# Layernorms of three groups of an expert pass moved into the token rounds of the landmark attention, its route in two parts

## The chip, the cores and the metric

The kernel runs on one core of a Trainium2 chip. The metric is the device time of one launch in microseconds (us), the median of several runs. The core has five engines with an instruction queue each: TensorE (PE, with its weight loads as PEld), VectorE (DVE), ScalarE (ACT), GpSimd (POOL) and SyncE (SP), which issues DMAs. They meet through semaphores only: an instruction raises one, another engine's queue waits for a value of it, and everything behind a waiting instruction in that queue waits too.

## The reference

`x` has four sequences of 512 tokens with 128 values each (2048 rows). Six residual layers follow one another; `ln` is a layernorm over the 128 values:

```python
x = x + 0.5 * ffn_a(ln(x))      # 8 experts, all computed, weights by a route
x = x + attn_landmark(ln(x))    # 16 heads of 8, 64 landmarks
x = x + 0.5 * ffn_a(ln(x))      # the second pass, which the change is about
x = x + 0.5 * ffn_b(ln(x))      # 32 experts, top 4, and a shared expert
x = x + attn_window(ln(x))
x = x + 0.5 * ffn_b(ln(x))
```

In `ffn_a` every token goes through all eight experts, `e_out = (silu(x Wg) * (x Wu)) Wd`, and the results are summed with weights from the route:

```python
inh = sigmoid(x @ Wr / temperature)
dist = |inh - 1/e|
w = exp(-dist / 0.1) * in_zone(inh)
# where no expert is in the zone: the two best of exp(-dist / 0.3), normalised
w = w / w.sum()
```

## The kernel before

All of `x` stays on the chip as 16 tiles of 128 tokens (`NT`), in four groups of four tiles (`NG`, `GW` = 512 columns). Each layer function writes out one instruction list per engine, in an order fixed by hand; what stands at which step is held in small tables such as `statistics_at = {1: 3}` (at step 1, group 3).

**Layernorm** (`Norm`, L185). Per group: `statistics` on VectorE (L193 to L198), `power` on GpSimd (L204, variance to the power of -0.5), `normalise` on VectorE (L211, four instructions), `transposes` on TensorE into bank 6 (L219), `copy` on ScalarE from bank 6 to `xnT` (L224). For the matmuls of three products the normalised input is split in a high part (`x_high`, by ScalarE for group 0 at L1107, else by VectorE at L1160) and a low part (`x_low`, GpSimd, L1071).

**Landmark attention** (`attn0`, L1313). It ends in token rounds, `for n in range(NT + 4)`, a pipeline over the 16 tiles. In round `n` TensorE does `scores1(n)` (L1809), `transpose1(n-1)` (L1818), `values1(n-2)` (L1827), `transpose_sv(n-3)` (L1834, bank 6) and `output(n-4)` (L1840). VectorE does `softmax1(n)` (L1649, L1650, twice each), `divide1(n-2)` (L1658, L1659) and `residual(n-4)` (L1665), which finishes a tile of `x`. ScalarE does `exp1(n)` (L1500, twice), `evict1(n-1)` (L1507, twice) and `evict_sv(n-3)` (L1514, bank 6). GpSimd splits the weights of the routed layer ahead of this.

**Second expert pass** (`ffn0` with `srt`, L1008). 32 steps of (group, expert), then 16 of a shared expert. At step `s` TensorE issues `gate_up(s + 1)` (L397 to L399 twice) and then `down(s)` (L1252); ScalarE `Silu(s)` (L1134) and `scale(s - 1)` (L1126), which multiplies by the route's weight table `wtab`; VectorE `hidden(s)` (L1167, the product into `hT`); GpSimd (steps 0 to 11) and later VectorE the sum into `x` (L1052). `down(s)` waits for `scale(s - 2)`, `Silu(s)` stands behind `scale(s - 2)` in ScalarE's queue. Experts 0 to 3 stay on the chip from the first pass; 4 to 7 are loaded again when the last residual is done (`SP.wait_ge(*updated[-1])`), and split at `weights_at`. Ahead of step 0 stand ten warming matmuls of `keep_busy(5)` (L172; two matmuls each), the layernorms of groups 0 and 1, and the first logits.

**Route.** `FFN0.logits` (L278) writes bank 7, `route(n)` on VectorE reads it (L305), ScalarE does three activations (`scalar_route`, L287 to L291), and VectorE goes on in pieces named powers, cubes (L309 to L317), zone, best (L319 to L328), two (L331 to L335), weights (L337 to L341, which end `wtab`). Before, the route runs in three parts: group 0, group 1, groups 2 and 3.

**The routed layer's sorting** overlaps the pass: its pieces for group `g` run at steps after `8 * (g + 1)` (`SOON`, `SPREAD`): for group 0 variance at step 8, normalise at 9, and the row numbers (L501) at step 14. GpSimd then issues 16 indirect writes per group (`pool_dispatch`, L446), and the layernorm power of the next group after the first 6, 4 or 3 of them.

Of the kernel before, what the change touches and what calls it, by code (L numbers as in the profile page):

```python
# [11 lines left out]
ALU = mybir.AluOpType  # L12
# [20 lines left out]
def build(nc, a, out):  # L33
# [8 lines left out]
    with ExitStack() as ctx:  # L42
# [223 lines left out]
        class FFN0:  # L266

            E = 8
            PARTS = ((0, 1), (1, 2), (2, NG))

            @staticmethod
            def logits(g, norm):

                PE.wait_ge(*norm.ready(g))
                if g in (1, 2):
                    PE.wait_ge(*route_exp_in(g))
# [5 lines left out]
            def scalar_route(n):  # L282

                lo, hi = FFN0.PARTS[n]
# [9 lines left out]
            def route(n):  # L294

                lo, hi = FFN0.PARTS[n]
# [7 lines left out]
                DVE.wait_ge(*logits_done(hi))  # L304
# [703 lines left out]
        def ffn0(updated, outer, norm, srt=None, following=None):  # L1008


            first = not x_high_ready.base
            inner = outer.enter_context(ExitStack())
            name = "01"[not first]
            experts = kept + [Expert(f"{n}_{name}", inner) for n in range(4, 12 if srt else 8)]
# [52 lines left out]
            def pool_engine():  # L1067
# [5 lines left out]
                norm.power(0)  # L1073
                norm.power(1)
                low(0)
                if first:
                    low_part(fresh[0], 0)
                    low_part(fresh[1], 1)
                if first:
                    low_part(fresh[2], 2)  # L1080
                    low_part(fresh[3], 3)
                else:
                    norm.power(2)
# [18 lines left out]
            def scalar_engine():  # L1102
                if first:
                    SCL.activation(primed[:, :], off_center[:, :], ACT.Silu)
                norm.copy(0)
                SCL.wait_ge(*norm.ready(0))
                SCL.copy(x_high[:, 0:GW], xnT[:, 0:GW]).then_inc(*x_high_ready.inc)  # L1107
                if first:
                    high_part(fresh[0], 0)
                    high_part(fresh[1], 1)  # L1110
                FFN0.scalar_route(0)
                norm.copy(1)
                if first:
                    high_part(fresh[2], 2)
                    high_part(fresh[3], 3)

                def scale(s):
                    g, e = divmod(s, rows)
                    if s in (0, rows, 2 * rows):
                        SCL.wait_ge(*wtab_ready(g + 1))  # L1120
# [8 lines left out]
                for s in range(steps):  # L1129
# [21 lines left out]
                    if s in scalar_route_at:  # L1151
                        FFN0.scalar_route(scalar_route_at[s])
# [3 lines left out]
            def vector_engine():  # L1156
# [12 lines left out]
                norm.statistics(0, updated[0])  # L1169
                norm.statistics(1, updated[1])  # L1170
                norm.normalise(0)
                if first:
                    DVE.wait_ge(*route_loaded(2))
                    DV(DVE.reciprocal(temp[:, 0:1], temp[:, 0:1]))
                norm.normalise(1)
                routes = [FFN0.route(n) for n in range(3)]
                assert next(routes[0]) == "read"
                if not first:
                    norm.statistics(2, updated[2])
                for piece in ("powers", "cubes"):  # L1180
# [1063 lines left out]
```

## Time and profile before

| | |
|---|---|
| median of 3 runs | 920.32 us (917.62 to 921.49) |
| profiled execution | 922.24 us |
| span of its instructions | 921.0 us |
| TensorE, busy share | 82% |
| VectorE / ScalarE / GpSimd | 59% / 47% / 54% |
| chain that ended last | TensorE 44%, GpSimd 18%, VectorE 16% |
| granted TensorE clock, mean | 0.928 |
| token rounds of the landmark attention | 251.6 to 333.1 us |
| second expert pass up to the last indirect write | 333.1 to 494.4 us |

Times in the rows are microseconds from the start of the span. A row of the timeline has start, duration, engine, line and operation, what is written from what, its shape and count, and in brackets how long the engine stood idle before it and whose instruction ended that. A count above one means merged instructions of the same kind, and the duration then runs from the first to the last.

### The profile page before, as it was taken

To read this page: it belongs to the slowest core of one execution; us is meant where nothing else is said; L and a number is where in the kernel's file an instruction comes from. 1 tells how busy PE (TensorE), PEld (TensorE's weight loads), DVE (VectorE), ACT (ScalarE), POOL (GpSimd) and SP (SyncE) were. 2 spreads that over 40 slices of the span, in tenths; PEclk is the share of its full clock that TensorE was granted. 3 is DMA by queue.
4 is the path that set the end of the run, shared out by engine and by line. 5 is a ranking of instruction groups with operands and counts; after the bars stand their busy time and mean duration, and the time that the engine had idled before them with its cause. 6 is when DMAs were issued, how large, how long until landed. Compare 5 with 4: busy or idle time off the path is not lost.

```text
span 921.0 us, 18707 instructions
## 1 busy us (share of the span) xinstructions
PE 757.0 (82%) x6380; PEld 618.2 (67%) x6380; DVE 546.9 (59%) x1659; ACT 430.3 (47%) x1105; POOL 495.3 (54%) x488
## 2 busy tenths in 40 slices
PE   7889979889999998888999789927888997789800
PEld 6778746579967776767777678824666786678700
DVE  5975575668577758878774344413877753344405
ACT  3657655656145545555522556630544323466600
POOL 4745540026282024656673677775347773677773
PEclk9999989999899989899999999977988999999955
DMA  9999999910050050001113544315001113344316
GB/s 222 216 210 216 216 216 214 208 28 4 6 172 9 1 144 17 2 32 38 45 57 77 143 111 127 109 52 206 1 26 58 54 57 100 97 123 122 88 51 233
DMA packets 125756, 94.65 MB, mean 103 GB/s; under 512 B 10624, under 2 KB 116480, under 8 KB 125664
## 3 DMA queue, kind: packets, MB, share of 16 engines
q1 hardware_dynamic: 113472, 71.19, 32.6%
q0 software_dynamic: 10176, 21.65, 6.9%
q8 instruction: 53, 0.87, 0.4%
q10 hardware_dynamic: 2016, 0.63, 0.3%
q14 instruction: 39, 0.32, 0.1%
HBM read 34.05 MB, written 59.38 MB: 101 GB/s over the span
## 4 chain that ended last, share of the span: by engine, by line
PE 44%; POOL 18%; DVE 16%; issue 10%; ACT 7%; DMA 4%; SPq 0%; ACTq 0%; POOLq 0%; DVEq 0%
POOL sorted_rows L446 11%; POOL expert_rows L708 5%; PE banks L1780 5%; PE banks L1252 4%; PE banks L856 3%; PE banks L1827 3%; PE banks L1809 3%; DVE h L819 2%; PE banks L864 2%; PE banks L858 2%; PE banks L857 2%; ACT sg L746 2%; PE banks L397 2%; PE banks L398 2%; PE banks L399 2%
## 5 line engine op out<-in xcount | busy, mean ns | idle before, releaser
L708 POOL DMA_INDIRECT expert_rows<-y,goal x190 | 181.9, 958 | 89.8 <-issue 52.9
L446 POOL DMA_INDIRECT sorted_rows<-rows_x,row_of x128 | 127.4, 995 | 68.1 <-issue 37.2
L1126 ACT ACTIVATE ys<-banks,wtab 128x128 f32<-128x128 f32 x256 | 73.3, 371 | 62.9 <-PE banks L1252 52.2
L819 DVE TENSOR_TENSOR h<-sg,banks 128x512 f32<-128x512 f32 (+1 forms) x50 | 33.3, 667 | 95.9 <-ACT sg L746 94.3
L397 PE MATMUL banks<-x_high,w_high 128*128 128x512 f32 x192 | 86.0, 448 | 0.4 <-POOL w_low L1005 0.4
L1052 POOL TENSOR_TENSOR x<-ys,x 128x512 f32<-128x512 f32 x44 | 56.8, 1292 | 53.0 <-ACT ys L1126 52.5
L1252 PE MATMUL banks<-w,hT 128*128 128x128 f32 x512 | 73.4, 288 | 11.9 <-DVE hT L1167 11.7
L1252 PEld LDWEIGHTS banks<-w,hT 128*128 128x128 f32 x512 | 67.0, 198 | 21.2 <-DVE hT L1167 18.6
L399 PE MATMUL banks<-x_high,w_low 128*128 128x512 f32 x192 | 77.7, 404 | 0.0
L398 PE MATMUL banks<-x_low,w_high 128*128 128x512 f32 x192 | 77.4, 403 | 0.0
L856 PE MATMUL banks<-routed_high,t_high 128*128 x192 | 60.0, 313 | 20.5 <-DVE t_low L800 11.5
L204 POOL TENSOR_TENSOR rstd<-rstd,mhalf 128x4 f32<-128x4 f32 x24 | 25.6, 1065 | 75.3 <-DVE rstd L198 75.0
L1167 DVE TENSOR_TENSOR hT<-sg,banks 128x512 f32<-128x512 f32 x64 | 43.8, 684 | 28.4 <-ACT sg L1134 26.4
L1412 POOL TENSOR_TENSOR routed_down<-E1T 128x512 f32<-128x512 f32 x10 | 12.8, 1309 | 86.5 <-ACT E1T L1494 86.5
L760 ACT ACTIVATE y<-banks,part 128x128 f32<-128x128 f32 x176 | 50.3, 369 | 19.0 <-PE banks L870 9.9
L856 PEld LDWEIGHTS banks<-routed_high,t_high 128*128 128x128 f32 x192 | 36.9, 192 | 31.0 <-issue 30.9
L172 PE MATMUL banks<-wqkv,ident 128*128 128x384 f32 x82 | 38.1, 622 | 23.3 <-DMA expert_rows<-y,goal 16.2
L857 PE MATMUL banks<-routed_low,t_high 128*128 x192 | 55.1, 287 | 0.0
L858 PE MATMUL banks<-routed_high,t_low 128*128 x192 | 55.0, 286 | 0.0
L870 PE MATMUL banks<-routed_down,hT 128*128 x384 | 52.3, 279 | 1.8 <-ACT hT L752 1.5
L746 ACT ACTIVATE sg<-banks 128x512 f32<-128x512 f32 x46 | 27.5, 598 | 52.1 <-PE banks L858 52.1
L870 PEld LDWEIGHTS banks<-routed_down,hT 128*128 128x128 f32 x384 | 47.7, 194 | 2.6 <-issue 2.6
(305 smaller groups left out, 1885.4 us busy)
## 6 DMA issues: line engine op xcount, KB each, us to landing
sorted_rows<-zeros SPq DMA_DIRECT2D x32, 1120.0 KB, 17.5
tile<-sorted_rows SPq DMA_DIRECT2D x192, 70.0 KB, 2.0
routed_low<-in_ffn_w SPq DMA_DIRECT2D x8, 512.0 KB, 3.8
w<-in_ffn_w SPq DMA_DIRECT2D x20, 192.0 KB, 3.7
expert_rows<-y,goal POOLq DMA_INDIRECT x190, 2.2
routed_down<-in_ffn_w SPq DMA_DIRECT2D x8, 256.0 KB, 5.1
sorted_rows<-rows_x,row_of POOLq DMA_INDIRECT x128
xnT<-expert_rows SPq DMA_DIRECT2D x2, 1024.0 KB, 5.6
```

The costliest lines, as they stand in the source:

```text
L397: PE.matmul(ps, expert.high[:, n, :], x_high[:, cols], start=True, stop=False)
L398: PE.matmul(ps, expert.high[:, n, :], x_low[:, cols], start=False, stop=False)
L399: return PE.matmul(ps, expert.low[:, n, :], x_high[:, cols], start=False, stop=True)
L446: POOL.indirect_dma_start(sorted_rows, bass.IndirectOffsetOnAxis(self.row_of[:, g, i:i + 1], 0), rows_x[:, 4 * g + i % 4, :], None).then_i ...
L708: POOL.indirect_dma_start(expert_rows, bass.IndirectOffsetOnAxis(goal[:, 4 * q + i:4 * q + i + 1], 0), y[q % 6][:, i * P:(i + 1) * P], Non ...
L856: PE.matmul(ps, t_high[q % 2][:, rows], routed.high[:, w, :].rearrange("p o c -> p (o c)"), start=True, stop=False)
L857: PE.matmul(ps, t_high[q % 2][:, rows], routed.low[:, w, :].rearrange("p o c -> p (o c)"), start=False, stop=False)
L858: last = PE.matmul(ps, t_low[q % 2][:, rows], routed.high[:, w, :].rearrange("p o c -> p (o c)"), start=False, stop=True)
L870: last = PE.matmul(bank_of_y(q, i), hT[q % 2][:, i * P:(i + 1) * P], routed.down[:, w, :].rearrange("p o c -> p (o c)"), start=True, stop= ...
L1052: engine.tensor_tensor(xg, ys[s % 2][:, :].rearrange("p (j d) -> p j d", d=D), xg, ALU.add).then_inc(*added.inc)
L1126: last = SCL.mul(ys[s % 2][:, j * P:(j + 1) * P], bank[4 + s % 2][:, j * P:(j + 1) * P], wtab[:, t, e:e + 1])
L1252: last = PE.matmul(bank[4 + s % 2][:, j * P:(j + 1) * P], hT[s % 2][:, j * P:(j + 1) * P], experts[s % rows].w[:, 2, :], start=True, stop= ...
```

## The change

In the second expert pass, the layernorms of groups 0, 1 and 2 are made in `attn0`, which now gets the pass's `Norm` as `following`. In the token rounds VectorE makes their statistics in rounds 7, 11 and 15, and normalises in rounds 9, 13 and 17; TensorE transposes in rounds 10, 14 and 18, between `scores1` and `transpose1`, and waits for ScalarE's copy ahead of `transpose_sv`, since both use bank 6. ScalarE copies in the same rounds behind `exp1`, and splits group 0 in round 12. GpSimd makes the three powers and the low part of group 0 after its weights.

The pass itself then starts with `gate_up(0)`: the warming matmuls, transposes and first logits ahead of it are gone. Logits of groups 0 to 2 follow behind `gate_up(0)`, once the last residual is done. Only group 3 is normalised in the pass (statistics first of all, normalise at step 2, logits at step 5). The route has two parts, group 0 and groups 1 to 3; the first is read when all three groups' logits are there, and its weights are due at step 1, those of the second at step 8. The first pass keeps its order. The steps of splits, low parts, weights and scalar route move as the tables show.

```diff
-            PARTS = ((0, 1), (1, 2), (2, NG))
+            PARTS = {True: ((0, 1), (1, 2), (2, NG)), False: ((0, 1), (1, NG))}
...
-            statistics_at = {2: 2, 4: 3} if first else {1: 3}
+            statistics_at = {2: 2, 4: 3} if first else {}
             power_at = {2: 2, 4: 3} if first else {0: 3}
-            normalise_at = {6: 2, 8: 3} if first else {2: 2, 3: 3}
-            transposes_at = {7: 2, 9: 3} if first else {3: 2, 4: 3}
-            copy_at = {8: 2, 10: 3} if first else {4: 2, 5: 3}
-            split_at = {3: 1, 9: 2, 11: 3} if first else {1: 1, 5: 2, 6: 3}
-            low_at = {4: 1, 9: 2, 11: 3} if first else {2: 1, 5: 2, 6: 3}
-            logits_at = {1: 1, 9: 2, 11: 3} if first else {1: 1, 5: 2, 6: 3}
-            scalar_route_at = {3: 1, 11: 2} if first else {2: 1, 7: 2}
-            weights_at = {1: (4, 5), 2: (6, 7)} if first else {0: (0, 1), 1: (2, 3), 6: (4, 5), 7: (6, 7)}
+            normalise_at = {6: 2, 8: 3} if first else {2: 3}
+            transposes_at = {7: 2, 9: 3} if first else {3: 3}
+            copy_at = {8: 2, 10: 3} if first else {4: 3}
+            split_at = {3: 1, 9: 2, 11: 3} if first else {2: 1, 4: 2, 6: 3}
+            low_at = {4: 1, 9: 2, 11: 3} if first else {4: 1, 6: 2, 8: 3}
+            logits_at = {1: (1, 1), 9: (2, 2), 11: (3, 0)} if first else {5: (3, 1)}
+            scalar_route_at = {3: 1, 11: 2} if first else {0: 0, 5: 1}
+            weights_at = {1: (4, 5), 2: (6, 7)} if first else {1: (0, 1), 2: (2, 3), 6: (4, 5), 7: (6, 7)}
...
                 if not first:
-                    routed_at = {0: ((0, "zone"), (0, "best"), (0, "two")), 1: ((0, "weights"),), 2: ((1, "read"),), 3: ((1, "powers"),),
-                                 4: ((1, "cubes"), (1, "zone")), 5: ((1, "best"),), 6: ((1, "two"),), 7: ((1, "weights"), (2, "read")),
-                                 8: ((2, "powers"), (2, "cubes")), 9: ((2, "zone"),), 10: ((2, "best"), (2, "two")), 11: ((2, "weights"),)}
+                    routed_at = {0: ((0, "powers"), (0, "cubes"), (0, "zone")), 1: ((0, "best"), (0, "two"), (0, "weights")),
+                                 5: ((1, "read"),), 6: ((1, "powers"), (1, "cubes")), 7: ((1, "zone"), (1, "best")),
+                                 8: ((1, "two"), (1, "weights"))}
...
                 else:
-                    keep_busy(5, bank[5])
-                norm.transposes(0)
...
+                    gate_up(0)
+                    PE.wait_ge(*updated[-1])
+                    for g in range(NG - 1):
+                        FFN0.logits(g, norm)
...
+            AHEAD = NG - 1
+            NEXT_STATISTICS = {TB * g + 7: g for g in range(AHEAD)}
+            NEXT_TRANSPOSED = {TB * g + 10: g for g in range(AHEAD)}
...
+                following.power(0)
+                following.power(1)
+                POOL.wait_ge(*x_high_ready(1))
+                POOL.tensor_tensor(x_low[:, 0:GW], xnT[:, 0:GW], x_high[:, 0:GW], ALU.subtract).then_inc(*x_low_ready.inc)
+                following.power(2)
...
                 for n in range(NT + 3):
                     if n < NT:
                         exp1(n)
+                    if n in NEXT_TRANSPOSED:
+                        following.copy(NEXT_TRANSPOSED[n])
+                    if n == 12:
+                        SCL.copy(x_high[:, 0:GW], xnT[:, 0:GW]).then_inc(*x_high_ready.inc)
                     if 0 < n <= NT:
                         evict1(n - 1)
...
                     if n > 3:
                         residual(n - 4)
+                    if n in NEXT_STATISTICS:
+                        following.statistics(NEXT_STATISTICS[n], res_done(n - 3))
+                    if n - 2 in NEXT_STATISTICS:
+                        following.normalise(NEXT_STATISTICS[n - 2])
...
                         scores1(n)
+                    if n in NEXT_TRANSPOSED:
+                        PE.wait_ge(*svT_ready(n - 3))
+                        following.transposes(NEXT_TRANSPOSED[n])
                     if 0 < n <= NT:
                         transpose1(n - 1)
                     if 1 < n <= NT + 1:
                         values1(n - 2)
+                    if n in NEXT_TRANSPOSED:
+                        PE.wait_ge(*following.ready(NEXT_TRANSPOSED[n]))
                     if 2 < n <= NT + 2:
                         transpose_sv(n - 3)
```

## Rows read from the trace of the kernel before

**Rows 1.** The chain of waits, from 395 us on: start us, us, what.

```profile
399.43 1.20 POOL sorted_rows L446
...
494.38 2.27 DMA sorted_rows<-rows_x,row_of
```

**Rows 2.** Busy time by stretch (token rounds): us, busy us and instructions of each engine, clock, DMA.

```profile
251.60:324.00 72.40, 71.66 (x445) 53.77 (x445) 52.32 (x102) 35.82 (x73) 26.75 (x16) 0.97 0.19 59
```

**Rows 3.** The timeline of VectorE: start, us, instruction, idle before and releaser in brackets.

```profile
408.52 1.28 DVE L211 TENSOR_SCALAR rows_x<-x,mv,rstd 128x128 f32<-128x128 f32 x4 [3.56 <-POOL rstd L204]
```

**Rows 4.** The timeline, one of the token rounds.

```profile
295.92 1.88 PE L1809 MATMUL banks<-KB,qT 128*128 128x512 f32 x4
...
296.99 0.69 DVE L1649 TENSOR_REDUCE m<-banks 128x8 f32<-128x512 f32 x1 [0.46 <-PE banks L1809]
...
299.76 0.63 ACT L1500 ACTIVATE routed_down<-routed_down 128x512 f32<-128x512 f32 x1 [0.70 <-DVE routed_down L1650]
...
300.59 0.59 PE L1809 MATMUL banks<-KB,qT 128*128 128x512 f32 x1
```

**Rows 5.** The timeline, end of the token rounds.

```profile
330.33 0.28 DVE L1665 TENSOR_TENSOR x<-banks,x 128x128 f32<-128x128 f32 x1
...
330.46 0.33 PE L1834 MATMUL banks<-ident,sv 128*128 128x128 f32 x1 [0.30 <-DVE sv L1659]
...
331.99 0.77 PE L1840 MATMUL banks<-wproj,svT 128*128 128x128 f32 x2 [0.47 <-DVE x L1665]
...
332.80 0.29 DVE L1665 TENSOR_TENSOR x<-banks,x 128x128 f32<-128x128 f32 x1 [0.95 <-PE banks L1840]
```

**Rows 6.** The timeline, start of the second expert pass.

```profile
332.55 5.86 PE L172 MATMUL banks<-wqkv,ident 128*128 128x384 f32 x10
...
335.79 2.36 DVE L211 TENSOR_SCALAR rows_x<-x,mv,rstd 128x128 f32<-128x128 f32 x8
...
338.89 0.59 ACT L224 COPY xnT<-banks 128x512 f32<-128x512 f32 x1 [7.79 <-PE banks L219]
...
339.52 1.06 PE L278 MATMUL banks<-Wr,xnT 128*128 128x8 f32 x8 [0.23 <-ACT xnT L224]
...
342.18 0.17 DVE L309 TENSOR_SCALAR r_home<-r_home 128x32 f32<-128x32 f32 x1
...
348.93 0.19 DVE L341 TENSOR_TENSOR wtab<-r_home,red_a 128x32 f32<-128x32 f32 x1
```

**Rows 7.** The timeline of VectorE: the product `hidden` of steps 2, 10 and 14.

```profile
350.82 0.69 DVE L1167 TENSOR_TENSOR hT<-sg,banks 128x512 f32<-128x512 f32 x1
...
382.62 0.68 DVE L1167 TENSOR_TENSOR hT<-sg,banks 128x512 f32<-128x512 f32 x1
...
394.87 0.68 DVE L1167 TENSOR_TENSOR hT<-sg,banks 128x512 f32<-128x512 f32 x1
```

**Rows 8.** The timeline of TensorE around 380 us.

```profile
380.19 2.08 PE L1252 MATMUL banks<-w,hT 128*128 128x128 f32 x8 [3.71 <-DVE hT L1167]
381.92 0.77 PE L397 MATMUL banks<-x_high,w_high 128*128 128x512 f32 x1
...
385.40 1.06 PE L1252 MATMUL banks<-w,hT 128*128 128x128 f32 x8
```

**Rows 9.** The timeline of VectorE between steps 2 and 11.

```profile
351.58 2.94 DVE L211 TENSOR_SCALAR rows_x<-x,mv,rstd 128x128 f32<-128x128 f32 x4
...
373.79 0.89 DVE L309 TENSOR_SCALAR r_home<-r_home 128x64 f32<-128x64 f32 x1
...
378.02 0.87 DVE L193 BATCH_NORM_STATS2 stats<-x 128x6 f32<-128x128 f32 x4
...
380.05 0.21 DVE L319 TENSOR_REDUCE red_a<-r_home 128x8 f32<-128x64 f32 x1
...
381.05 1.65 DVE L211 TENSOR_SCALAR rows_x<-x,mv,rstd 128x128 f32<-128x128 f32 x4
...
387.60 0.22 DVE L341 TENSOR_TENSOR wtab<-r_home,red_a 128x64 f32<-128x64 f32 x1
```

More of the change, by code:

```diff
@@ L293, in route @@
             @staticmethod
-            def route(n):
-                lo, hi = FFN0.PARTS[n]
+            def route(n, parts, made):
+                lo, hi = parts[n]
                 ids, N = slice(4 * lo, 4 * hi), 4 * (hi - lo)
@@ L1013, in ffn0 @@
             name = "01"[not first]
+            parts = FFN0.PARTS[first]
+            made = [hi for lo, hi in parts] if first else [NG - 1, NG]
             experts = kept + [Expert(f"{n}_{name}", inner) for n in range(4, 12 if srt else 8)]
@@ L1071, in low @@
                     POOL.tensor_tensor(x_low[:, cols], xnT[:, cols], x_high[:, cols], ALU.subtract).then_inc(*x_low_ready.inc)
-                norm.power(0)
-                norm.power(1)
-                low(0)
                 if first:
[L1077 to L1083, printed above, removed]
+                    norm.power(0)
+                    norm.power(1)
+                    low(0)
+                    for i in range(4):
+                        low_part(fresh[i], i)
                 for s in range(POOL_ADDS):
@@ L1118, in scale @@
                     g, e = divmod(s, rows)
-                    if s in (0, rows, 2 * rows):
+                    if s in range(0, rows * len(parts), rows):
                         SCL.wait_ge(*wtab_ready(g + 1))
@@ L1167, in hidden @@
                     DVE.tensor_tensor(hT[s % 2][:, :], sg[s % 2][:, :], bank[2 + s % 2][:, :], ALU.mult).then_inc(*hidden_done.inc)
-                norm.statistics(0, updated[0])
-                norm.statistics(1, updated[1])
-                norm.normalise(0)
+                routes = [FFN0.route(n, parts, made[n]) for n in range(len(parts))]
                 if first:
+                    norm.statistics(0, updated[0])
+                    norm.statistics(1, updated[1])
+                    norm.normalise(0)
                     DVE.wait_ge(*route_loaded(2))
                     DV(DVE.reciprocal(temp[:, 0:1], temp[:, 0:1]))
[L1175 to L1180, printed above, removed]
-                    assert next(routes[0]) == piece
+                    norm.normalise(1)
+                    for piece in ("read", "powers", "cubes"):
+                        assert next(routes[0]) == piece
+                else:
+                    norm.statistics(NG - 1, updated[NG - 1])
+                    assert next(routes[0]) == "read"
                 routed_at = {0: ((0, "zone"), (0, "best"), (0, "two")), 1: ((0, "weights"),), 3: ((1, "read"),),
@@ L1296, in ffn0 @@
                 srt.tiles()
-            stage_ends(2 * NG if srt else NG, steps, fresh_loads, 3 + (NG if srt else 0), 9 + (NG if srt else 0))
+            stage_ends(2 * NG if srt else NG, steps, fresh_loads, len(parts) + (NG if srt else 0), 3 * len(parts) + (NG if srt else 0))
             x_low_ready.ends(NG)
-            wtab_ready.ends(3)
+            wtab_ready.ends(len(parts))
             scaled_done.ends(STEPS)
```

53 lines of the change are left out of this document (26 added, 27 removed).

## The prediction

> **What bounds the kernel now.** I read the chain of waits first, because the change can only count where that chain runs through it. Over the second pass of the first expert layer the chain ends on GpSimd: 64 indirect writes (16 for each token group) that start at 399.4 us and run to 494.4 us [rows 1]. Three waits for later groups lie inside those 95 us, but each hangs on the writes themselves: the layernorm power of group 1 is queued on GpSimd behind six writes, and VectorE stood idle 3.56 us for it [rows 3]. So whatever happens between the token rounds and 399.4 us reaches the end only as a shift of the first write, and that write waits for one thing, the row numbers of group 0, made by VectorE at step 14 of the expert pass (`"rows"`, `s = 14`). My question is when step 14 comes.
>
> Two stretches lie ahead of it. In the token rounds TensorE is the bound: 71.66 us busy in 72.40 us at a granted clock of 0.97 [rows 2]. In the expert steps nobody is busy throughout; each step is a ring TensorE, ScalarE, VectorE, TensorE, and the longest link of the step sets its pace.
>
> **The token rounds: a loss.** A round lasts 4.67 us (score matmuls at 295.92 and at 300.59), without a gap on TensorE; VectorE has 0.46 us idle ahead of its maximum, and ScalarE's second exponential begins at 299.76, 3.84 us into the round [rows 4]. Three things come in per group.
> - Statistics (four bn_stats of 0.87 us [rows 9], with the two steps behind them some 1.45 us, an estimate) in rounds 7, 11, 15. They make VectorE late by 1.0 us; its idle time and the wait ahead of its division take that back within the next round, and no TensorE wait comes nearer than that. The powers run on GpSimd, busy 26.75 of the 72.40 us with sixteen instructions [rows 2], all ahead of the first power. Cost: nothing, and 1.0 us each if the idle time were gone.
> - Normalise in rounds 9, 13: eight took 2.36 us [rows 6], so four take 1.18, and the next maximum is 0.7 to 0.8 us late.
> - Rounds 10, 14: TensorE has four transposes more (0.45 us), and must then wait until ScalarE has copied bank 6 before `transpose_sv`. ScalarE reaches that copy only after its second exponential: 3.84 + 0.76 late + 0.63 + a copy of 0.59 [rows 6] = 5.8 us into the round, while TensorE stands there at 4.75 us (0.37 us ahead of the round's end, plus its transposes). Stall 0.95 us, together 1.4 us a round, 2.8 us for two. With the copy wholly hidden it would be 0.9 in all, with late VectorE not caught up 4.
> - Group 2 lands in the tail (round 18), where nothing covers it. Now `transpose_sv` of the last tile runs at 330.46, right behind the residual at 330.33 [rows 5]. After: that residual, four normalisations (to 331.8), four transposes at the lower clock (332.7), copy (333.35), only then `transpose_sv`, 2.9 us later; the last projection and residual (331.99, 332.80) follow it. Group 0's split on ScalarE (round 12) has more than 0.5 us of slack.
>
> The rounds end 5.7 us later: last residual at 338.8 in place of 333.1. Bounds 3 and 8.
>
> **The start of the expert pass.** What goes: the ten warming matmuls of 5.86 us, two layernorms in a row, transposes, copy, split (332.55 to about 341.5), and a table load on the path [rows 6]. `gate_up(0)` follows the last projection at 338.5. What the warming did goes too: it raised the clock. At the lower level (1.2 GHz) one `down` took 1.73 us, from 380.19 to 381.92, against half that at 2.4 GHz (2.08 against 1.06 as durations), and six `gate_up` matmuls with four transposes 3.5 us; the level lasted 5.2 us after a TensorE idle time of 3.71 us [rows 8]. In the tail TensorE is mostly idle, so I take the lower level for the first 5 us: `gate_up(0)` 2.6 us to 341.1, then three groups of logits (1.06 us each with latency at the higher level [rows 6]; 1.6, 1.2, 0.8 as the clock rises) to 344.7, since part 0 may only be read when all three are in. At the higher level they would end at 342.3. Read and three activations 1.2 us: 345.9. From its first VectorE operation to the weight table part 0 took 342.18 to 349.12, with two products inside [rows 6]; without them 5.5 us, and now one lies inside. So the first weight table comes at 351.8, **2.6 us later** than now: the saved start has been spent by the tail and by the logits.
>
> ScalarE's `scale(0)` waits for that table, and `Silu(2)` is queued behind it, so `hidden(2)` moves from 350.82 [rows 7] to 353.5. TensorE has done `gate_up(3)` by 351.2 and idles 3 us there; as the nearest case is the 3.71 us above [rows 8], I take the lower clock again.
>
> **Steps 2 to 10, link by link** (times between one `hidden` and the next):
> - 2 to 3: product 0.6, normalise of group 3, split 0.45: 3.0. Beside GpSimd's adds such a normalise took 2.94, later 1.65 us, alone 1.18 [rows 6, 9]; 1.9 taken.
> - 3 to 4: 2.0, 4 to 5: 3.0, TensorE with part of it at the lower clock.
> - 5 to 6: 4.6, a new series: `down(4)` 0.85, `gate_up(6)` 1.4, logits 0.8, read 0.3, three activations 0.95 and only then `Silu(6)` 0.5, as `scalar_route(1)` stands ahead of it.
> - 6 to 7: product 0.6, powers and cubes of twelve tiles 3.2, split 0.45: 4.2. For eight tiles they took 4.2 us under GpSimd's adds (373.79 to 378.02) [rows 9], alone about 2; bounds 2 and 6.3.
> - 7 to 9: zone, best, two, weights. For eight tiles 380.05 to 387.8, less two products and a normalise of 1.65 [rows 9], is 4.8 us; twelve tiles lie between 4.8 and 7.2, 6.0 taken. With two products and the statistics of 1.45: 8.7.
> - 9 to 10: the power on GpSimd and a normalise, 2.4.
>
> Sum 27.9 us, so `hidden(10)` at 381.4; now it is at 382.62, 31.8 us after `hidden(2)` [rows 7]. What makes this shorter: statistics and normalise of group 2, one whole part of the route with its small instructions, and step 4, which is free. From 10 to 14 the order is the same but for two route pieces; now 12.25 us [rows 7], and by the same links 12.4, as the transposes of the routed layer start when they did and the matmuls of step 9 to 11 run at the lower clock as now. `hidden(14)` at 393.8 in place of 394.87: **1.1 us earlier**. No DMA is moved; the weight loads on SyncE's queue start 5.7 us later and are wanted 7 us after that.
>
> **How the numbers follow.** The profiled execution took 922.24 us, 1.9 above the median of 920.32; I set the shift on the median: 920.3 - 1.1 = 919.2, said as **919.0 us**. Within 0.5% (4.6 us) is about what a measurement of this kernel can't tell from no change.
>
> **Rivals.**
> - *The clock holds* (chance 0.25). If the 3 us and the later 2.3 us idle times don't drop the clock, links 3 to 5 lose 2.0 us and those behind step 9 about 2.3 us: hidden(14) is 5.4 us early, 915 us. For it: both idle times are shorter than the 3.71 us that lay ahead of the lower clock now [rows 8]; against: that is the nearest row there is.
> - *GpSimd holds VectorE up, slower* (0.15). Between steps 5 and 9 GpSimd has four adds, two low parts of x and four of weights, back to back, exactly where the twelve-tile route runs. If the twelve-tile operations pay what the powers of eight tiles paid (4.2 against 2), powers cost 6.3 in place of 3.2, the ten operations of two and weights 5.2 in place of 2.5, the normalise 2.9 in place of 1.9: 6.8 us more, so 5.7 us slower than now, 926. It is slower than before once these pieces lose more than 1.1 us against my links. For it: 2.94 against 1.18 [rows 6, 9]; against: zone to weights of eight tiles kept to 4.8 us [rows 9].
> - *Nothing arrives* (0.1). Should the first write be held by something else, say GpSimd's own adds 8 to 11 behind the power, the time stays within 1 us of 920. Against: these adds end at about 391.
>
> My forecast has 0.5. The Trainium skill bears on the second rival (SBUF — State Buffer, Who interferes with whom): VectorE and GpSimd share one pair of ports as an exclusive lock, and tensor_scalar in its two-port mode is among those that block fully. By that rule alone the second rival's 926 us is the time, where the rows that my sum goes by leave 919.
>
> Faster by over 0.5% gets 0.25 (the first rival and the low end of the round cost), slower 0.15, within 0.5% 0.60. Range 911.5 to 926: the first rival together with 3 us of cheaper rounds, and the second.
>
> **What would show it.** In the profile after: scores of rounds 10 and 14 to 11 and 15 at 6.1 us in place of 4.67, with a TensorE wait for ScalarE's copy; last residual 5 to 6 us later; `gate_up(0)` right behind the last projection at the lower clock; weight table of part 0 some 2.6 us later; steps 5 to 9 at 4 to 5 us, VectorE the engine waited for; the first write near 398 and the stretch from it to the last still 95 us. I am wrong if that stretch changes, if the rounds keep 4.67 us, or if the steps behind 2 run at TensorE's pace of 2.4 us.

## The result and the profile after

The median went from 920.32 us (917.62 to 921.49, ten runs) to **928.34 us** (926.21 to 932.83, ten runs): ratio 1.0100, 95% interval 1.0082 to 1.0118. This ratio and those below are of mean times; the two medians alone give 1.0087. The profiled execution took 926.71 us (span 925.5, mean granted clock 0.922) where that of before took 922.24 (921.0, 0.928). The profiles are therefore 4.5 us apart and the medians 8.0; both differences come back below.

The chain of waits after, from 400 us on (start us, us, what):

```profile
404.13 1.20 POOL sorted_rows L446
...
499.05 2.27 DMA sorted_rows<-rows_x,row_of
```

Against [rows 1] both ends have moved by the same 4.7 us: 95 us lie between them before and after, so the loss is made ahead of the first write. The timeline of round 10, which takes in a layernorm, from its scores to those of round 11, and below them the scores of round 15:

```profile
295.57 1.88 PE L1825 MATMUL banks<-KB,qT 128*128 128x512 f32 x4
...
297.30 0.63 PE L219 MATMUL banks<-ident,rows_x 128*128 128x128 f32 x4
...
299.88 0.63 ACT L1508 ACTIVATE routed_down<-routed_down 128x512 f32<-128x512 f32 x1 [0.70 <-DVE routed_down L1662]
300.42 0.57 ACT L224 COPY xnT<-banks 128x512 f32<-128x512 f32 x1
...
301.04 0.33 PE L1850 MATMUL banks<-ident,sv 128*128 128x128 f32 x1 [0.54 <-ACT xnT L224]
...
301.43 1.88 PE L1825 MATMUL banks<-KB,qT 128*128 128x512 f32 x4
...
321.51 1.88 PE L1825 MATMUL banks<-KB,qT 128*128 128x512 f32 x4
```

The round takes 5.86 us in place of 4.67 [rows 4]: TensorE makes four transposes more and stands for 0.54 us until ScalarE, behind its second exponential, has copied bank 6. The tail of the rounds after:

```profile
330.12 2.77 PE L1843 MATMUL banks<-WB,E1T 128*128 128x18 f32 x16 [0.39 <-DVE sv L1671]
...
333.64 0.29 DVE L1677 TENSOR_TENSOR x<-banks,x 128x128 f32<-128x128 f32 x1
333.85 1.11 DVE L211 TENSOR_SCALAR rows_x<-x,mv,rstd 128x128 f32<-128x128 f32 x4
335.06 1.08 PE L219 MATMUL banks<-ident,rows_x 128*128 128x128 f32 x4 [1.46 <-issue]
336.18 0.58 ACT L224 COPY xnT<-banks 128x512 f32<-128x512 f32 x1 [2.70 <-PE banks L219]
336.81 0.48 PE L1850 MATMUL banks<-ident,sv 128*128 128x128 f32 x1 [0.68 <-ACT xnT L224]
...
339.00 0.29 DVE L1677 TENSOR_TENSOR x<-banks,x 128x128 f32<-128x128 f32 x1 [0.95 <-PE banks L1856]
```

Normalise, transposes and copy of group 2 run one after another, and the last tile's transpose waits for them, where it ran right behind the residual before [rows 5]. The last residual comes at 339.00 in place of 332.80, **6.2 us later**. The start of the expert pass, and the products `hidden` of steps 2 and 14:

```profile
338.61 0.77 PE L397 MATMUL banks<-x_high,w_high 128*128 128x512 f32 x1
...
341.29 2.74 PE L278 MATMUL banks<-Wr,xnT 128*128 128x8 f32 x24
...
350.92 0.19 DVE L341 TENSOR_TENSOR wtab<-r_home,red_a 128x32 f32<-128x32 f32 x1
...
352.81 0.69 DVE L1163 TENSOR_TENSOR hT<-sg,banks 128x512 f32<-128x512 f32 x1 [1.69 <-ACT sg L1130]
...
399.57 0.68 DVE L1163 TENSOR_TENSOR hT<-sg,banks 128x512 f32<-128x512 f32 x1
```

The first weight table is 2.0 us later than before [rows 6], so 4.2 of the 6.2 us have been regained there. `hidden(2)` is 2.0 us late and `hidden(14)` 4.7 us [rows 7]: the expert steps, which were to gain, lose 2.7 us. They lose it in two links. The first, VectorE from `hidden(6)` to `hidden(7)` with powers and cubes of the twelve-tile part between, and GpSimd over the same stretch and over the second link:

```profile
365.63 0.69 DVE L1163 TENSOR_TENSOR hT<-sg,banks 128x512 f32<-128x512 f32 x1 [1.56 <-ACT sg L1130]
...
367.33 1.41 DVE L312 SCALAR_TENSOR_TENSOR r_home<-r_home 128x96 f32<-128x96 f32 x1
...
370.17 1.20 DVE L316 TENSOR_TENSOR r_home<-r_home 128x96 f32<-128x96 f32 x1
371.40 1.20 DVE L317 TENSOR_TENSOR r_home<-r_home 128x96 f32<-128x96 f32 x1
372.64 0.83 DVE L1156 CAST x_high<-xnT 128x512 fp32r<-128x512 f32 x1
373.39 0.68 DVE L1163 TENSOR_TENSOR hT<-sg,banks 128x512 f32<-128x512 f32 x1
...
382.58 0.69 DVE L1163 TENSOR_TENSOR hT<-sg,banks 128x512 f32<-128x512 f32 x1
383.77 4.01 DVE L211 TENSOR_SCALAR rows_x<-x,mv,rstd 128x128 f32<-128x128 f32 x4 [0.51 <-POOL rstd L204]
387.71 1.27 DVE L1163 TENSOR_TENSOR hT<-sg,banks 128x512 f32<-128x512 f32 x2
```

```profile
367.32 1.30 POOL L1055 TENSOR_TENSOR x<-ys,x 128x512 f32<-128x512 f32 x1 [2.02 <-ACT ys L1122]
368.57 1.44 POOL L1005 TENSOR_TENSOR w_low<-w,w_high 128x256 fp32r<-128x256 f32 x2
369.98 1.28 POOL L1055 TENSOR_TENSOR x<-ys,x 128x512 f32<-128x512 f32 x1
371.21 1.27 POOL L1074 TENSOR_TENSOR x_low<-xnT,x_high 128x512 fp32r<-128x512 f32 x1
372.45 1.60 POOL L1005 TENSOR_TENSOR w_low<-w,w_high 128x256 fp32r<-128x256 f32 x2
...
383.71 1.28 POOL L1055 TENSOR_TENSOR x<-ys,x 128x512 f32<-128x512 f32 x1
384.95 1.28 POOL L1074 TENSOR_TENSOR x_low<-xnT,x_high 128x512 fp32r<-128x512 f32 x1
386.19 1.26 POOL L1055 TENSOR_TENSOR x<-ys,x 128x512 f32<-128x512 f32 x1
```

Read the ends. GpSimd's sum ends at 368.62 and VectorE's L312 at 368.74; the next sum at 371.26 and L316 at 371.37; the low part at 372.48 and L317 at 372.60. GpSimd works without a gap from 367.32 to 374.05, and from L312 on each VectorE instruction up to L317 lasts until one of GpSimd's has ended, whatever its own size. Powers and cubes take 6.4 us (366.24 to 372.64). TensorE waits 5.19 us for the product and then works at the lower clock (granted 0.52 from 374 to 379 us):

```profile
374.12 2.07 PE L1248 MATMUL banks<-w,hT 128*128 128x128 f32 x8 [5.19 <-DVE hT L1163]
```

The second link is the sorting's normalise, 4.01 us beside three GpSimd instructions in a row; before it took 1.65 [rows 9], beside a single sum (380.58 to 381.84). In between the pass runs about as foreseen.

### The profile page after: what moved, and what is told of

Its sections match the earlier page's. It is cut to its first block, busy times and chain, and to the rows that moved or that the text cites. A ratio compares the mean times of both kernels' runs of the same rounds, so it can differ in the third digit from the quotient of the medians.

```text
span 925.5 us, 18640 instructions
## 1 busy us (share of the span) xinstructions
PE 756.3 (82%) x6360; PEld 617.1 (67%) x6360; DVE 547.4 (59%) x1637; ACT 428.7 (46%) x1103; POOL 495.1 (53%) x488
## 4 chain that ended last, share of the span: by engine, by line
PE 39%; POOL 21%; DVE 18%; issue 12%; ACT 6%; DMA 3%; SPq 0%; ACTq 0%; POOLq 0%; DVEq 0%
POOL sorted_rows L446 11%; POOL expert_rows L708 8%; PE banks L1796 5%; PE banks L1248 3%; PE banks L856 3%; PE banks L1843 3%; PE banks L1825 2%; PE banks L858 2%; PE banks L857 2%; PE banks L399 2%; PE banks L397 2%; PE banks L398 2%; DVE hT L1163 2%; DVE h L819 2%; PE banks L864 2%
## 5 line engine op out<-in xcount | busy, mean ns | idle before, releaser
L446 POOL DMA_INDIRECT sorted_rows<-rows_x,row_of x128 | 127.4, 995 | 66.6 <-issue 37.2
L746 ACT ACTIVATE sg<-banks 128x512 f32<-128x512 f32 x46 | 27.5, 598 | 52.6 <-PE banks L858 52.6
L172 PE MATMUL banks<-wqkv,ident 128*128 128x384 f32 x72 | 32.2, 602 | 23.1 <-DMA expert_rows<-y,goal 16.6
```

Source lines behind the costliest of these rows:

```text
L446: POOL.indirect_dma_start(sorted_rows, bass.IndirectOffsetOnAxis(self.row_of[:, g, i:i + 1], 0), rows_x[:, 4 * g + i % 4, :], None).then_i ...
```

## The experiments

Four theories. **G**: GpSimd's instructions hold VectorE's up in links 6 to 7 and 9 to 10. **S**: a part of twelve tiles is simply long. **R**: what is lost ahead of the last residual reaches the end. **C**: without the warming matmuls TensorE starts the pass at 1.2 GHz, and the executions differ in when it rises. Each ratio is against the kernel before on the same chip.

**The changed kernel again.**

> The changed kernel itself, beside the runs below, so that each of them is compared with it on the same chip. All theories: about 928 us, 8 us above the kernel before; the first indirect write 4 to 5 us later than before, the powers and cubes of the twelve-tile part 6.4 us, the sorting's normalise at step 9 4.0 us. If the profiled execution shows only 4.5 us of the 8 again, the rest lies outside the stretch that was changed.

929.11 us, ratio 1.0063 (1.0029 to 1.0098, four runs). This time the profiled execution took 929.08 us, and TensorE shows where it differs from the first:

```profile
342.09 5.12 PE L278 MATMUL banks<-Wr,xnT 128*128 128x8 f32 x24
```

The same 24 matmuls of the logits take 5.12 us in place of 2.74. The last residual is 0.8 us later than in the first profile, the first weight table 3.2 (354.10), the first write 2.45 (406.58). The links 6 to 7 and 9 to 10 are 7.18 and 5.15 us, long again.

**Low parts early** (G against S): the weights of the four shared experts and x_low of groups 1 and 2 reach GpSimd one to three steps sooner.

```diff
-            split_at = {3: 1, 9: 2, 11: 3} if first else {2: 1, 4: 2, 6: 3}
-            low_at = {4: 1, 9: 2, 11: 3} if first else {4: 1, 6: 2, 8: 3}
+            split_at = {3: 1, 9: 2, 11: 3} if first else {2: 1, 3: 2, 6: 3}
+            low_at = {4: 1, 9: 2, 11: 3} if first else {3: 1, 4: 2, 8: 3}
...
-            weights_at = {1: (4, 5), 2: (6, 7)} if first else {1: (0, 1), 2: (2, 3), 6: (4, 5), 7: (6, 7)}
+            weights_at = {1: (4, 5), 2: (6, 7)} if first else {1: (0, 1), 2: (2, 3), 3: (4, 5), 4: (6, 7)}
```

> The splits of the four shared experts' weights go from steps 6 and 7 to steps 3 and 4, the low parts of groups 1 and 2 from behind the sums 4 and 6 to behind 3 and 4, so that GpSimd has only its sums while VectorE does the powers and cubes of twelve tiles. Theory G (GpSimd's instructions hold VectorE's): powers and cubes fall from 6.4 us to 2 to 3.5, TensorE's idle time ahead of down(7) from 5.2 us to under 2.5, the first write comes 3 to 4 us earlier, time 924 to 925. Theory S (the twelve-tile part is simply long, a series of small instructions): powers and cubes stay above 5 us, time 928. Theory R (the loss is made in the token rounds and the tail, and everything behind only carries it): no change, 928.

926.06 us, ratio 1.0045 (1.0002 to 1.0089): by time alone it can't be told from the changed kernel beside it (1.0063). By the trace link 6 to 7 is 5.58 us in place of 7.76, with the same twelve tiles; link 9 to 10, which the edit doesn't touch, stays at 5.14. Powers and cubes took 4.6 us (364.93 to 369.53), not the 2 to 3.5 expected, and TensorE still waited 3.02 us for `hidden(7)`: an x_low and two sums ran beside them all the same.

**x_low of group 3 late** (the same for the other link).

```diff
-            low_at = {4: 1, 9: 2, 11: 3} if first else {4: 1, 6: 2, 8: 3}
+            low_at = {4: 1, 9: 2, 11: 3} if first else {4: 1, 6: 2, 10: 3}
```

> Only the low part of group 3 on GpSimd goes from behind the sum of step 8 to behind that of step 10, away from the sorting's normalise at step 9. Theory G: that normalise falls from 4.0 to 2.7 us (two sums remain beside it), the first write 1.3 us earlier, time 926.5 to 927. Theories S and R: nothing, 928.

926.69 us, ratio 1.0058 (1.0024 to 1.0092). Here the normalise takes 2.07 us in place of 4.01 (2.7 were expected) and link 9 to 10 3.19 in place of 5.13, while link 6 to 7 keeps 7.79. Each edit moves its own link by about 2 us and leaves the other.

**Both orders on GpSimd together**: the edit of the low parts early, with this line in its place.

```diff
-            low_at = {4: 1, 9: 2, 11: 3} if first else {4: 1, 6: 2, 8: 3}
+            low_at = {4: 1, 9: 2, 11: 3} if first else {3: 1, 4: 2, 10: 3}
```

> The two changes of order on GpSimd together and nothing else: low parts of the weights and of x one to three steps earlier (as in the run with early weights), x_low of group 3 at step 10 (as in the run with it alone). If GpSimd's instructions are what lengthens the two links, each link keeps its gain: hidden 6 to 7 near 5.6 us in place of 7.76 and hidden 9 to 10 near 3.2 in place of 5.13, the first write some 4 us earlier than in the changed kernel for the same last residual, time near 924.5. If the two gains are one and the same (the second link is long because the first one shifted GpSimd's sums), one of the links stays long and the time is that of either alone, near 926.5.

923.17 us (twelve runs), ratio **1.0042 (1.0026 to 1.0057)**, apart from the 1.0100 (1.0082 to 1.0118) of the first comparison, though not from the 1.0063 (1.0029 to 1.0098) of the four later runs of the changed kernel. VectorE's timeline of this kernel, link 6 to 7 and the sorting's normalise, then GpSimd beside them:

```profile
364.53 0.69 DVE L1163 TENSOR_TENSOR hT<-sg,banks 128x512 f32<-128x512 f32 x1 [1.56 <-ACT sg L1130]
...
367.34 0.26 DVE L312 SCALAR_TENSOR_TENSOR r_home<-r_home 128x96 f32<-128x96 f32 x1
...
367.81 1.32 DVE L315 TENSOR_TENSOR r_home<-r_home 128x96 f32<-128x96 f32 x1
369.16 0.26 DVE L316 TENSOR_TENSOR r_home<-r_home 128x96 f32<-128x96 f32 x1
369.46 0.26 DVE L317 TENSOR_TENSOR r_home<-r_home 128x96 f32<-128x96 f32 x1
...
370.09 0.68 DVE L1163 TENSOR_TENSOR hT<-sg,banks 128x512 f32<-128x512 f32 x1
...
380.47 2.06 DVE L211 TENSOR_SCALAR rows_x<-x,mv,rstd 128x128 f32<-128x128 f32 x4 [0.51 <-POOL rstd L204]
```

```profile
367.69 1.33 POOL L1055 TENSOR_TENSOR x<-ys,x 128x512 f32<-128x512 f32 x1 [0.45 <-ACT ys L1122]
...
380.40 1.27 POOL L1055 TENSOR_TENSOR x<-ys,x 128x512 f32<-128x512 f32 x1
```

The lines that took 1.41, 1.20 and 1.20 us take 0.26 each where no GpSimd instruction runs; L315, beside the sum of 367.69, takes 1.32. Powers and cubes are 4.6 us (365.13 to 369.72). Links 6 to 7 and 9 to 10 are 5.56 and 3.18 us; the two gains add up. G holds by the trace; the time agrees with it as far as the two figures for the changed kernel allow.

**The route in three parts again** (S).

```diff
-            PARTS = {True: ((0, 1), (1, 2), (2, NG)), False: ((0, 1), (1, NG))}
+            PARTS = {True: ((0, 1), (1, 2), (2, NG)), False: ((0, 1), (1, 2), (2, NG))}
...
+                                 3: ((1, "powers"), (1, "cubes"), (1, "zone")), 4: ((1, "best"), (1, "two"), (1, "weights")),
+                                 5: ((2, "read"),), 6: ((2, "powers"), (2, "cubes")), 7: ((2, "zone"), (2, "best")),
+                                 8: ((2, "two"), (2, "weights"))}
```

> The route is in three parts again, as before (group 0, group 1, groups 2 and 3); the layernorms stay in the token rounds. Part 1 is read at once, its powers to zone stand at step 3, the rest at step 4; the last part, now of eight tiles, keeps the steps of the twelve-tile part. Theory S (twelve tiles in one part are the loss): steps 6 to 9 lose 2 us or more, steps 3 and 4 gain 3 to 4, time 926 to 930. Theory G: the powers of eight tiles under the same GpSimd instructions stay at 5 to 6 us, so the last part saves under 1.5 us and part 1 costs 2 to 4 at steps 3 and 4, where GpSimd is busy as well: 929 to 932.

929.79 us, ratio 1.0084 (1.0055 to 1.0112). The part that runs at step 6 now has eight tiles, 64 columns in place of 96:

```profile
370.85 1.35 DVE L314 SCALAR_TENSOR_TENSOR r_home<-r_home 128x64 f32<-128x64 f32 x1
...
373.60 1.18 DVE L317 TENSOR_TENSOR r_home<-r_home 128x64 f32<-128x64 f32 x1
```

A third fewer columns, and the instructions beside GpSimd last as long; link 6 to 7 is 7.0 us. Powers and cubes take 5.05 us (369.73 to 374.78) in place of 6.4, as L312 ran before the first sum (370.59, 0.22 us). The time was expected at 929 to 932 by G and at 926 to 930 by S, so it does not decide; by these lines S falls: the length is GpSimd's, not the part's.

**ScalarE's copy between the two exponentials** (R, the stall of rounds 10 and 14).

```diff
                     for h in range(2):
+                        if h and t in NEXT_TRANSPOSED:
+                            following.copy(NEXT_TRANSPOSED[t])
                         SCL.wait_ge(*e1_in(2 * t + h + 1))
...
-                    if n in NEXT_TRANSPOSED:
+                    if n in NEXT_TRANSPOSED and n >= NT:
                         following.copy(NEXT_TRANSPOSED[n])
```

> ScalarE copies bank 6 in rounds 10 and 14 between its two exponentials in place of behind both. Theory R (TensorE's wait for that copy costs 0.95 us a round): rounds 10 and 14 take 5.1 us from scores to scores in place of 6.1, the last residual 1.9 us earlier, time 926 to 927. If the rounds stay at 6.1 us, what TensorE waits for is VectorE's late maximum, not the copy, and the time stays at 928 to 929.

930.62 us, ratio 1.0100 (1.0070 to 1.0131): no gain in the time. Rounds 10 and 14 shrink to 5.14 and 5.15 us, four transposes and no stall, and the last residual comes 2.0 us sooner (336.99). But in the profiled execution the logits took 5.12 us, the weight table came 14.35 us behind the residual in place of 11.92, and the first write lay only 1.9 us ahead (402.26). Alone this edit stays inconclusive.

**Group 2's transposes and copy behind the last projection** (R, the tail).

```diff
                         evict_sv(n - 3)
+                following.copy(AHEAD - 1)
...
-                    if n in NEXT_TRANSPOSED:
+                    if n in NEXT_TRANSPOSED and n < NT:
                         PE.wait_ge(*svT_ready(n - 3))
...
                         output(n - 4)
+                following.transposes(AHEAD - 1)
```

> Transposes and copy of group 2 go from round 18, ahead of the last transpose of the attention output, to behind the last projection. Theory R: the last residual comes 2.9 us earlier (336.1 in place of 339.0), the logits lose part of it to the transposes and the copy that now stand ahead of them, the first weight table 1.5 to 2.5 us earlier, time 925.5 to 927. Theory G: the start is earlier by as much, but steps 6 and 9 stay as long, so the first write moves with the start, the same 1.5 to 2.5 us; it tells whether a shift of the start arrives at the end. If it doesn't arrive (928), the pace of the later steps takes it.

926.06 us, ratio 1.0043 (1.0017 to 1.0069). From the scores of round 15 (322.28) to the last residual (336.92) it takes 14.64 us in place of 17.49, so the tail gives 2.85 us back, and the first write comes 2.6 us sooner (401.50). By the ratios it lies 2 us from the changed kernel on its own chip, inside the intervals.

**Both moves in the rounds together**: the last two edits, nothing else.

> The two changes in the token rounds together and nothing else: ScalarE's copy between the two exponentials, and group 2's transposes and copy behind the last projection; GpSimd's order as in the changed kernel. If the loss ahead of the last residual is what reaches the end, the residual lies at 334 to 335 in place of 339 and the time near 925. If the loss behind it is the whole of it (GpSimd's hold), what is won ahead is waited for behind and the time stays within 1 us of 928.5. With the run that has GpSimd's changes alone it also says whether the sum of the parts makes the 918.8 of the run with all: that wants about 4 to 5 us from each.

925.30 us (twelve runs), ratio **1.0046 (1.0025 to 1.0067)**. The last residual is at 334.16, 4.8 us sooner. The profiled execution was one with logits of 5.12 us (928.09 us). Against the 1.0100 of the first comparison R holds in the time with both edits: what is won ahead of the residual reaches the end. In this profile the first write (402.41) is 1.7 us earlier than in the first profile of the changed kernel and 4.2 earlier than in the second, whose logits were as slow; by the traces alone the share that arrives stays uncertain.

**All of it**: both orders on GpSimd and both moves in the rounds.

> The weights' splits early and the low parts out of the way (the low part of group 3 behind the sum of step 10), the copy between the exponentials, and group 2's transposes and copy behind the last projection, together. If the costs found so far add up (4 us for GpSimd, 1.9 for the copy, 2 for the tail), the first write comes 7 to 8 us earlier than in the changed kernel, at 396 to 398, and the time is 920 to 922, no slower than the kernel before. If one hides behind another, 924 to 926.

**918.77 us** (917.86 to 922.70, ten runs), ratio **0.9985 (0.9963 to 1.0008)**. In shares of the time before: the changed kernel +1.00%, with GpSimd's order +0.42, with the rounds' moves +0.46, with both -0.15. The two parts take off 0.58 and 0.54, together 1.12; measured together they take off 1.15, some 10 us. Two losses of about 5 us each that don't depend on one another. Each share is uncertain by some 0.2 points (2 us), and by the four runs of the changed kernel that gave 1.0063 the losses would be smaller; that they add up rests on the ten runs of the first comparison. The profile (VectorE's last residual, GpSimd's first write):

```profile
333.81 0.29 DVE L1678 TENSOR_TENSOR x<-banks,x 128x128 f32<-128x128 f32 x1 [0.95 <-PE banks L1857]
```

```profile
394.66 1.20 POOL L446 DMA_INDIRECT sorted_rows<-rows_x,row_of  x1 [8.13 <-DVE row_of L501]
```

The residual is 1.0 us later than before [rows 5] and the first write 4.8 us earlier [rows 1]: the saving of the change is there. The interval still touches no change, so nothing faster than the kernel before is shown.

**Warming matmuls in the tail** (C).

```diff
                         PE.wait_ge(*svT_ready(n - 3))
+                        if n > NT:
+                            keep_busy(5, bank[0])
                         following.transposes(NEXT_TRANSPOSED[n])
+                        if n > NT:
+                            keep_busy(2, bank[0])
```

> Fourteen matmuls of 384 columns, as the kernel before had ahead of its expert pass, are put back on TensorE in round 18, ten ahead of the transposes of group 2 and four behind them. Theory C (gate_up(0) and the three groups of logits run at the lower clock, in some executions to the end, since nothing warms TensorE any more): gate_up(0) and the logits take 1.4 + 2.4 us in place of 2.7 and 2.7 to 5.1, the first weight table comes 9 to 10 us behind the last residual in place of 11.9 to 14.3, and the time is 925 to 926 with a narrower spread. The ten ahead of the transposes take some 5 to 6 us at the lower clock and can push the last residual back by up to 4 us; then the gain is gone and the time is 928 to 930. Theories G and R expect no gain.

929.36 us (928.16 to 930.35, six runs), ratio 1.0095 (1.0066 to 1.0123). The logits:

```profile
343.63 2.74 PE L278 MATMUL banks<-Wr,xnT 128*128 128x8 f32 x24
```

`gate_up(0)` ran at 2.4 GHz (granted clock 1.00), the weight table came 10.84 us behind the residual in place of 11.92, but the residual itself 3.4 us later (342.44). In the sum nothing is gained: the clock can be had, for about as much as it gives.

**`gate_up(1)` ahead of the logits**, on the kernel with all changes (C, at no cost to the residual).

```diff
                     PE.wait_ge(*updated[-1])
+                    gate_up(1)
                     for g in range(NG - 1):
                         FFN0.logits(g, norm)
                 for s in range(steps):
-                    if s + 1 < steps:
+                    if s + 1 < steps and (first or s):
                         gate_up(s + 1)
...
```

> The run with all changes, and gate_up(1) issued ahead of the three groups of logits in place of behind them. If the low clock of the start comes from TensorE having too little to do between the last projection and step 1, these dense matmuls of 512 columns raise it before the logits, which then take 2.74 us and not up to 5.1; they also stand 1.3 to 2.5 us in front of the logits. So the weight table should come 11 to 13 us behind the last residual in each execution, the spread of the times be narrower than 5 us, and the median within 1.5 us of 918.8. If the clock has nothing to do with the spread, only the delay remains: some 2 us slower, near 921, with the same spread.

921.17 us (917.85 to 925.58, twelve runs), ratio 1.0005 (0.9986 to 1.0024). In the profile the clock rose at the end of `gate_up(0)` already (0.63 us a matmul up to 336.88, 0.39 from 337.62), so that `gate_up(1)` ran wholly at 2.4 GHz and the logits took 2.74 us; whether `gate_up(1)` would have raised it isn't shown. The weight table came 13.9 us behind the residual, outside the 11 to 13 expected, since `gate_up(1)` stood in front. The spread is 7.7 us, no narrower (4.8 in the run with all changes), and the median is where pure delay was to put it, though by the ratios the two runs overlap. What spreads the times stays open.

## Why the prediction was wrong

It said 919.0 us, no measurable change; the kernel became 0.9 to 1.0% slower, outside the range.

- **First write sets the end, 95 us kept:** right, 94.9 us before and after, but the equal sum is luck. Group 1's first write came 29.0 us behind group 0's in place of 27.5, and group 2's 25.0 us behind group 1's in place of 26.6: TensorE had one stretch at the lower clock before (mean granted clock 0.86 from 34 to 46 us behind the first write) and one after, but earlier (0.89 from 7 to 22 us).
- **Token rounds, 1.4 us a round and 2.9 in the tail, +5.7:** near in sum, +6.2, but by misses that cancel. From the scores of round 10 to those of round 15 the rounds lost 2.6 us (25.94 less 23.33, as those of round 15 stood at 319.25 before), where 2.8 was said. The stall was 0.54, not 0.95 (its own terms, 5.82 less 4.75, give 1.07). The tail lost 3.9 (17.49 from the scores of round 15 to the last residual, less 13.55): the 2.9, some 0.2 more, and 0.8 because the last value matmuls ran 2.77 us where they ran 1.93 before. And the scores of round 10 stood 0.35 us earlier than before, which nothing in the prediction had.
- **The start at the lower clock, table at 351.8:** the profile has it done at 351.11 (the prediction's own terms, 345.9, 5.5 and a product of 0.7, give 352.1), and `hidden(2)` at 352.81 for 353.5. But a single value was given to what differs by execution: the logits ended at 344.0 here and at 347.2 in the second profile, and the bounds (342.3 to 344.7) left the slower one out. That second execution took 929.08 us, close to the median of 928.34; the first, at 926.71, lay near the low end. The first lies 1.6 us under its median and the profile of before 1.9 above its own; this is how 4.5 us between profiles goes with 8.0 between medians. How many executions are like the second isn't known, so of the 8.0 us these 3.5 are not traced.
- **The links: here it failed.** Between `hidden`s, in us, from the product rows:

| link | said | after | GpSimd's order mended | all mended |
|---|---|---|---|---|
| 2 to 3, 3 to 4 | 3.0, 2.0 | 4.35, 0.59 | 4.37, 0.93 | 4.36, 0.94 |
| 4 to 5, 5 to 6 | 3.0, 4.6 | 3.18, 4.70 | 2.77, 4.71 | 2.90, 4.70 |
| **6 to 7** | **4.2** | **7.76** | 5.56 | 5.31 |
| 7 to 9 | 8.7 | 9.19 | 9.18 | 8.91 |
| **9 to 10** | **2.4** | **5.13** | 3.18 | 3.19 |
| 2 to 10 | 27.9 | 34.90 | 30.70 | 30.31 |
| 10 to 14 | 12.4 | 11.86 | 12.32 | 11.17 |

So `hidden(14)` came at 399.57 where 393.8 was said. Two terms make 6.3 of the 7.0 us that are missing in steps 2 to 10. "Powers and cubes of twelve tiles 3.2", taken between bounds of 2 and 6.3, measured 6.4. "The power on GpSimd and a normalise, 2.4" had no bound at all and measured 5.1. The bound for the powers was scaled from eight tiles by columns, and the value between the bounds was a guess at how much of GpSimd's work would overlap. The runs show that for instructions that GpSimd holds the columns don't count, and that GpSimd's queue does: the changed kernel has two sums, the low parts of the shared experts' weights and x_low of group 2 in a row on GpSimd just as the twelve-tile part begins, and x_low of group 3 between two sums beside the normalise.

- **The rival that came true** is the second, GpSimd holding VectorE up, 926 us at a chance of 0.15. Its price for group 3's normalise (2.9; 2.94 measured) was right. Its 6.3 for the powers came out by luck: it is the 4.2 us of eight tiles times the columns, and the columns don't count. For two and weights it was too dear (from 377.87 to 381.24, 3.4 us where 5.2 was said), since only one sum ran there, and the link 9 to 10 was not in it, so that its total lies close by luck too. That the pieces of eight tiles had kept to 4.8 us was read as evidence against it. It was evidence only that little was queued on GpSimd then. The Trainium skill's rule (SBUF — State Buffer, Who interferes with whom) is that a VectorE instruction with two SBUF inputs contends with a GpSimd instruction that reads SBUF, and that one which finds the shared ports taken blocks fully. The trace agrees: L316 lasts 1.20 us beside GpSimd and 0.26 without.
- **The clock holds:** fell, at both places that it named. TensorE stood idle 1.89 us ahead of `down(2)` (353.55), not 3, and from 355.13 on the matmuls of `gate_up` ran at the lower level, 0.63 us each. Behind step 9 it stood idle 1.97 us ahead of the transposes (387.84), and `gate_up` ran at 0.63 us a matmul from 390.23 on.
- **Nothing arrives:** fell; the first write moved and the end with it.

That a held instruction costs one GpSimd instruction whatever its columns stood in the trace of the kernel before already, in the part of group 1 at step 3:

```profile
356.01 1.12 DVE L311 TENSOR_SCALAR r_home<-r_home 128x32 f32<-128x32 f32 x1
357.17 1.22 DVE L312 SCALAR_TENSOR_TENSOR r_home<-r_home 128x32 f32<-128x32 f32 x1
```

They end at 357.13 and 358.39, each 0.04 or 0.05 us behind a GpSimd instruction of 1.3 us; alone, at 342.66 and 342.81, the same two took 0.12 and 0.19 us. The prediction went by the eight-tile rows and left these out.

Behind the last residual the changed kernel took 65.1 us to the first write, 1.5 less than before (66.6); the prediction needed 6.8 less to pay for the rounds. With GpSimd's order mended it is 61.3, 5.4 less: the layernorms and the route part that left the pass were worth about that, and the rounds cost 6.2.

## What to carry to other kernels

Before VectorE work is moved, list what GpSimd has queued in the new place: with a gapless GpSimd queue, price each VectorE instruction that shares its ports at one GpSimd instruction, however few columns it has, and look for steps where that queue is empty. Work put into a loop whose bound engine has no gaps is paid for in full, and in-order queues add to it; put a copy where its engine is idle, and the last group behind the last instruction that the end waits for. Where saving and cost are both near 5 us, the sum's sign hangs on the term without a bound, so bound every link from both sides.

## What the runs showed of the hardware that was not expected

- Where GpSimd's queue has no gap, the VectorE instructions that it holds alternate with it one for one: in the changed kernel four normalisations (1.1 us alone, 333.85) take 4.01 us beside three GpSimd instructions of 1.28, and 2.06 beside one.
- The clock at the logits differs between executions. TensorE was busy without a gap from the last projection on, and the 24 logits took 2.74 us at a granted clock of 1.00 in one profile and 5.12 us at 0.50 in another; in the latter `gate_up(1)` ran its first matmuls at 1.2 GHz too, 0.63 us each. Of the ten profiles with neither warming nor `gate_up(1)` ahead of the logits three show 5.12. The Trainium skill (TensorE: Matmul & The Clock Gate, Part 1: The HAM clock gate) says that the number of matmuls at the lower level differs between runs of the same kernel; these two profiles agree, and their difference of 2.4 us is some 30% of the change in the median.
- The clock fell earlier in the tail than before: the last value matmuls took 2.77 us for 1.93, at a mean granted clock of 0.66 for 1.00, although only two rounds had been lengthened. Why was not tried.
- The stretch from the first to the last indirect write was 94.9 to 95.0 us in most profiles and 96.3 to 96.5 in four of the experiments, those with x_low late alone, the copy between alone, all changes, and the warming. The rows show the clock in it: a stretch at the lower level ahead of group 1's rows or of group 2's costs some 1.6 us, the others had one of the two, and these four had both (mean granted clock 0.89 from 7 to 22 us behind the first write and 0.86 from 34 to 46). What decides whether it falls is open; it costs the run with all changes some 1.4 us.
